# The first expert phase of a macaron block: constant products up to the first gate, token tiles on two DMA queues, and a new order in the first chunk

## The chip, the cores and the metric

The kernel runs on one core of a Trainium2 chip. The metric is the device time of one execution, in microseconds. A core has TensorE (matrix products), VectorE, ScalarE and GpSimd, and SyncE (SP), which issues DMAs; ScalarE can issue DMAs too.

## The reference

A feed-forward block with experts, an attention block, and the same feed-forward block again, each added to the tokens x (4 x 1024 tokens of 256 features):

```python
def moe_forward(x, w_gate_router, w_gate_proj, w_up_proj, w_down_proj):
    scores = jnp.einsum('bsd,ed->bse', x, w_gate_router)
    topk_scores, topk_idx = jax.lax.top_k(scores, TOP_K)            # 2 of 8 experts
    topk_probs = jax.nn.softmax(topk_scores, axis=-1)
    weights = jnp.sum(topk_probs[..., None] * jax.nn.one_hot(topk_idx, E, dtype=x.dtype), axis=-2)
    gate = jnp.einsum('bsd,efd->bsef', x, w_gate_proj)              # E * F = 8 * 96 = 768
    up = jnp.einsum('bsd,efd->bsef', x, w_up_proj)
    hidden = jax.nn.silu(gate) * up
    return jnp.einsum('bsef,edf,bse->bsd', hidden, w_down_proj, weights)

x = x + 0.5 * moe(layernorm(x))
x = x + attention(layernorm(x))
x = x + 0.5 * moe(layernorm(x))
```

All is float32. The change touches only the first feed-forward block.

## The kernel before, in words

The tokens stay in SBUF in one tensor `x`, 32 tiles of 128 tokens. `moe_phase` runs twice, as `moe1` (with `load`: it brings in tokens and weights) and as `moe2` (with `store`), with the attention between them. A phase works through eight chunks of 512 tokens (four tiles, `CT = 4`). The 768 hidden features are six blocks of 128 (`FB = 6`).

For a chunk c: VectorE takes the tokens' mean and variance (`statistics`), GpSimd makes 1/sqrt(variance) (`rstd_of`), VectorE writes the normalised tokens `xn` (`normalise`), TensorE transposes them in two halves (`transposes`, `transpose`, L275), ScalarE copies each half to `xt_hi` in a rounded form (`xt_high`, L156) and VectorE writes the rest to `xt_lo` (`xt_low`, L237). Each float32 product is three products of rounded halves (`split_terms`): a gate or an up block is six MATMULs of 128x512 (L304, `product`), one group of the down product 18 of 128x256 (L731, `down`). The weights are split in the same way: for part n ScalarE makes the high half (`weight_high(n)`, L486) and VectorE the low half (`weight_low(n)`, L576). The parts in order are the router, the first gate block, the first up block, the other five gate blocks, the other five up blocks, and the down weights; the names of the numbers are

```python
GATE0_READY, UP0_READY, GATES_READY, UPS_READY = 2, 3, 4, 5
```

so that `weight_low(UPS_READY)` is the down weights.

The router's product of a chunk (`logits`, L284) is copied out by ScalarE (`logits_out`, L160), transposed to tokens by TensorE (`logits_by_token`, L293), searched by VectorE (`top_two`, L247 to L261), made into two probabilities by ScalarE (`pair_weights`) and spread over the features by GpSimd (`token_weights`, `wrep`). TensorE transposes that (`weight`, L317) and so gives `wb_ps`. Per block the chain is: gate and up products, `silu` (ScalarE, L492), `gate_up` (VectorE, L582), `weigh` (VectorE, L588), `hi` (ScalarE, L496), `low` (VectorE, L593). When all six blocks of a chunk have their halves, the chunk's four `down` groups follow; they stand in the next chunk's `chunk()`, after its second block, and `residual` (VectorE, L598) adds each to `x`. The transposes of the chunk after it stand between these groups.

The engines run side by side, each through its own program in the order in which it is written, and wait for one another by semaphores. So the order of the work is the order of the lines in the five engine functions of `moe_phase`; an instruction that waits holds everything behind it on its engine. The first chunk is written out by hand, since there the weights and tokens are still arriving. VectorE's statistics of chunk 1 run in chunk 0; those of chunk 2 run in chunk 1 (`late=True`), and those of a chunk c + 2 in chunk c from there on. `mv` and `rstd` are single buffers. On TensorE chunks 1 to 6 are a loop of three rounds with two chunks in its body, and chunk 7 follows.

Until the first tokens are there TensorE runs 11 products of constants (L770) into a bank that is free. `transposes_by_tile` (L221) then transposes the first chunk tile by tile as the tiles are normalised. The DMA queues: SP issues the four tiles of the first chunk one by one, then the table `iota`, then the second chunk and the down weights, then one chunk at a time, each after the one before has landed. ScalarE issues the identity, the first gate block, the router, the first up block, the other gates and the other ups.

Of the kernel before, what the change touches and what calls it, by code (L numbers as in the profile page):

```python
# [31 lines left out]
P = 128  # L32
# [6 lines left out]
CT = 4  # L39
# [64 lines left out]
class Prep:  # L104
# [111 lines left out]
    def transposes_by_tile(self, pe, banks):  # L216

        for t in range(CT):
# [103 lines left out]
def moe_phase(nc, name, x, consts, w, banks, prep, warm, load=None, store=None, fold=None, after=None):  # L322
# [5 lines left out]
    with ExitStack() as ctx:  # L328
# [52 lines left out]
        if load is not None or store is not None:  # L381
            @block.sync
            def _(sp):
                if load is not None:
                    for t in range(CT):
                        sp.dma_start(x[:, t, :], load["x"][:, t, :]).then_inc(tile_in[t], 16)
                    sp.dma_start(iota[:, :], load["iota"]).then_inc(small_in, 16)
# [26 lines left out]
        def _(pool):  # L414
            if load is not None:
# [6 lines left out]
                for h in range(CT // 2):  # L422
                    prep.rstd_of_pair(pool, h)
                prep.rstd_of(pool, 1)
                prep.token_weights(pool, 0, None)
# [18 lines left out]
            else:  # L444
                for c in range(2, CHUNKS):
                    if c > 2:
                        prep.rstd_of(pool, c)
                    prep.token_weights(pool, c - 1, wb_made)
                    if c == 2:
                        prep.rstd_of(pool, c)  # L450
# [21 lines left out]
        def _(act):  # L472
            if load is not None:
                act.dma_start(ident[:, :], load["ident"]).then_inc(id_in, 16)
                act.dma_start(raw_gu[:, :, 0:P], load["w_gate"][:, :, 0:P]).then_inc(gate_in[0], 16)
                act.dma_start(raw_rt[:, :, :], load["w_router"]).then_inc(rt_in, 16)
# [52 lines left out]
            if load is not None:  # L529
# [4 lines left out]
                weight_high(UP0_READY)  # L534
                silu(0, 0)
                prep.logits_out(act, 0, misc_ps)
                weight_high(GATES_READY)
                prep.pair_weights(act, 0)
                silu(0, 1)
                weight_high(UPS_READY)  # L540
                silu(0, 2)
                prep.xt_high(act, 1, 1, 0, early_ps)
                hi(0, 0, 0)
                prep.xt_high(act, 1, 1, 1, misc_ps)
                hi(0, 0, 1)
                silu(0, 3)
                prep.logits_out(act, 1, misc_ps)
                hi(0, 0, 2)
                hi(0, 0, 3)
                silu(0, 4)  # L550
                prep.pair_weights(act, 1)
                hi(0, 0, 4)
                silu(0, 5)
# [17 lines left out]
        def _(dve):  # L571
# [29 lines left out]
            def chunk(c, par, first, last, late=False):  # L601
# [3 lines left out]
                if late:  # L605
                    prep.statistics(dve, c + 1)
                elif not first and not last:
                    prep.normalise(dve, c + 1)
                elif first:
                    prep.xt_low(dve, c + 1, 1 - par, 0, misc_ps)  # L610
                weigh(c, 0)
                gate_up(c, 1)
                if late:
                    prep.normalise(dve, c + 1)
# [28 lines left out]
            if load is not None:  # L643
# [8 lines left out]
                prep.statistics(dve, 1)  # L652
# [4 lines left out]
                prep.normalise(dve, 1)  # L657
                gate_up(0, 1)
                weigh(0, 0)
                prep.xt_low(dve, 1, 1, 0, early_ps)  # L660
                weigh(0, 1)
# [836 lines left out]
```

## Time and profile before

| | |
|---|---|
| time, median of 3 runs | 667.71 us (665.84 to 668.02) |
| the profiled execution | 668.25 us |
| its span | 666.4 us |
| TensorE busy | 650.6 us, 98% |
| VectorE busy | 453.7 us, 68% |
| ScalarE busy | 242.9 us, 36% |
| GpSimd busy | 120.4 us, 18% |
| mean granted clock of TensorE | 0.992 |

The span is from the first to the last instruction. A time in a row is counted in us from the span's start. A matmul's recorded duration is longer than its share of the engine, as matmuls overlap; the distance from start to start tells what one costs. In a timeline "idle before" is the time that the engine stood still before the row, with the one that released it. `PEclk` is the clock that was granted to TensorE, 1.00 being 2.4 GHz and 0.50 being 1.2 GHz.

### The profile page before, as it was taken

What the parts mean: (1) busy time and instruction counts of PE and PEld (TensorE: products, weight loads), DVE (VectorE), ACT (ScalarE), POOL (GpSimd) and SP (SyncE); (2) the same over time, 40 slices, a digit from 0 to 9 for tenths busy, and PEclk for the clock granted to TensorE, in tenths of its full rate; (3) what the DMA queues carried; (4) which work ended last, traced back from release to release, by engine and by line L of the source; (5) the groups of instructions that cost most, each with busy time, mean ns of one, the idle gap of its engine ahead of it and who ended that gap; (6) DMA issues with size and microseconds to landing.
All of it is one profiled execution on the core that took longest, in us unless ns stands there. A gap on an engine that the chain in (4) does not pass through costs nothing. (4 is left out here: it accounts for less than half of the span.)

```text
span 666.4 us, 11307 instructions
## 1 busy us (share of the span) xinstructions
PE 650.6 (98%) x4051; PEld 563.2 (85%) x4051; DVE 453.7 (68%) x1263; ACT 242.9 (36%) x519; POOL 120.4 (18%) x197
## 2 busy tenths in 40 slices
PE   7989999999999998999999999999999999999998
PEld 4778978889787897999999998887888978889788
DVE  5975666857657466876876857767686666766553
ACT  4422242323323333444444444444232333323321
POOL 2111140313102403321321302101011010100100
PEclk7989999999999999999999999999999999999999
DMA  7480003000000000000000000000000000000101
GB/s 241 134 250 2 1 0 94 0 0 0 0 0 1 1 1 0 2 0 2 0 2 0 2 2 0 2 0 1 33 1 32 0 31 31 0 31 0 33 0 64
DMA packets 17016, 16.67 MB, mean 25 GB/s; under 512 B 1744, under 2 KB 16464, under 8 KB 16976
## 3 DMA queue, kind: packets, MB, share of 16 engines
q1 hardware_dynamic: 15472, 14.51, 6.9%
q10 hardware_dynamic: 1504, 1.65, 0.8%
q8 instruction: 22, 0.36, 0.2%
q14 instruction: 18, 0.15, 0.1%
HBM read 11.96 MB, written 4.19 MB: 24 GB/s over the span
## 5 line engine op out<-in xcount | busy, mean ns | idle before, releaser
L304 PE MATMUL s<-xt_hi,gu_hi 128*128 128x512 f32 x384 | 124.7, 406 | 0.6 <-ACT xt_hi L156 0.6
L304 PE MATMUL s<-xt_lo,gu_hi 128*128 128x512 f32 x384 | 121.4, 397 | 0.0
L304 PE MATMUL s<-xt_hi,gu_lo 128*128 128x512 f32 x384 | 121.0, 396 | 0.0
L582 DVE TENSOR_TENSOR moe_gu<-moe_sg,s 128x512 f32<-128x512 f32 x96 | 65.8, 685 | 79.6 <-PE s L304 47.6
L496 ACT ACTIVATE moe_h_hi<-moe_hid 128x512 fp32r<-128x512 f32 x96 | 60.7, 632 | 157.4 <-DVE moe_hid L588 156.6
L731 PE MATMUL q<-dn_hi,moe_h_hi 128*128 128x256 f32 x384 | 110.6, 288 | 0.8 <-DVE moe_h_lo L593 0.8
L731 PE MATMUL q<-dn_hi,moe_h_lo 128*128 128x256 f32 x384 | 108.5, 283 | 0.0
L731 PE MATMUL q<-dn_lo,moe_h_hi 128*128 128x256 f32 x384 | 108.5, 282 | 0.0
L304 PEld LDWEIGHTS s<-xt_lo,gu_hi 128*128 128x128 f32 x384 | 72.5, 189 | 17.7 <-DVE xt_lo L237 0.3
L304 PEld LDWEIGHTS s<-xt_hi,gu_lo 128*128 128x128 f32 x384 | 72.3, 188 | 17.7
L304 PEld LDWEIGHTS s<-xt_hi,gu_hi 128*128 128x128 f32 x384 | 68.9, 189 | 16.0 <-issue 1.2
L492 ACT ACTIVATE moe_sg<-s 128x512 f32<-128x512 f32 x96 | 56.6, 589 | 54.8 <-PE s L304 50.8
L731 PEld LDWEIGHTS q<-dn_hi,moe_h_hi 128*128 128x128 f32 x384 | 73.1, 190 | 2.0 <-DVE moe_h_lo L593 1.2
L731 PEld LDWEIGHTS q<-dn_lo,moe_h_hi 128*128 128x128 f32 x384 | 73.2, 191 | 0.5
L593 DVE TENSOR_TENSOR moe_h_lo<-moe_hid,moe_h_hi 128x512 fp32r<-128x512 f32 x96 | 69.2, 721 | 6.3 <-ACT moe_h_hi L496 4.7
L731 PEld LDWEIGHTS q<-dn_hi,moe_h_lo 128*128 128x128 f32 x384 | 73.1, 190 | 0.0
L588 DVE TENSOR_TENSOR moe_hid<-moe_gu,q 128x512 f32<-128x512 f32 x96 | 65.5, 683 | 4.5 <-PE q L317 1.2
L598 DVE TENSOR_TENSOR x<-q,x 128x256 f32<-128x256 f32 (+1 forms) x64 | 27.1, 423 | 50.1 <-PE q L731 50.1
L1358 PE MATMUL q<-att_v_hi,att_pt_hi 128*128 128x256 f32 x144 | 43.1, 300 | 0.8 <-DVE att_pt_lo L1204 0.3
L1110 ACT ACTIVATE att_prob<-s,att_bias 128x128 f32<-128x128 f32 (+7 forms) x32 | 23.8, 743 | 52.4 <-DVE att_bias L1196 52.4
L1358 PE MATMUL q<-att_v_lo,att_pt_hi 128*128 128x256 f32 x144 | 40.7, 282 | 0.0
L1358 PE MATMUL q<-att_v_hi,att_pt_lo 128*128 128x256 f32 x144 | 40.6, 282 | 0.0
(203 smaller groups left out, 1058.1 us busy)
## 6 DMA issues: line engine op xcount, KB each, us to landing
x<-in_x SPq DMA_DIRECT2D x7, 512.0 KB, 3.5
out<-x SPq DMA_DIRECT2D x7, 512.0 KB, 2.9
moe_raw_gu<-in_wq SPq DMA_DIRECT2D x3, 512.0 KB, 8.1
moe_raw_gu<-in_proj SPq DMA_DIRECT2D x3, 512.0 KB, 5.1
wq_proj<-in_w_down SPq DMA_DIRECT2D x1, 768.0 KB, 11.5
moe_raw_gu<-in_w_gate ACTq DMA_DIRECT2D x1, 640.0 KB, 7.7
moe_raw_gu<-in_w_up ACTq DMA_DIRECT2D x1, 640.0 KB, 9.6
x<-in_x SPq DMA_DIRECT2D x4, 128.0 KB, 3.1
```

Source lines behind the costliest of these rows:

```text
L304: last = self.nc.tensor.matmul(out, self.w[a][:, k, block_of], b[:, par, k, :], start=i == 0, stop=i == len(terms) - 1)
L492: nc.scalar.activation(sg[:, fb % 2, :], gate_ps[fb % 2], ACT.Silu).then_inc(silu_done, 1)
L496: nc.scalar.activation(h_hi[:, par, fb, :], hid[:, fb % 2, :], ACT.Copy).then_inc(hi_done, 1)
L582: nc.vector.tensor_tensor(gu[:, fb % 2, :], sg[:, fb % 2, :], up_ps[fb % 2], ALU.mult).then_inc(gu_done, 1)
L588: nc.vector.tensor_tensor(hid[:, fb % 2, :], gu[:, fb % 2, :], wb_ps, ALU.mult).then_inc(hid_done, 1)
L593: nc.vector.tensor_tensor(h_lo[:, par, fb, :], hid[:, fb % 2, :], as_f32(h_hi[:, par, fb, :]), ALU.subtract).then_inc(lo_done, 1)
L598: nc.vector.tensor_tensor(x[:, c * CT + k, :], dn_ps[k % 2][:, 0:D], x[:, c * CT + k, :], ALU.add).then_inc(dn_free, 1)
L731: last = nc.tensor.matmul(dn_ps[t % 2][:, 0:D], a[:, par, fb, t * P:(t + 1) * P], w[b][:, fb, :], start=i == 0, stop=i == len(terms) - 1)
L1110: nc.scalar.activation(prob[:, g % 2, 0:n], s_ps[g % 2][:, 0:n], ACT.Exp, bias=bias[:, g % 2:g % 2 + 1], accum_out=total[:, g % 2:g % 2 + ...
L1358: last = nc.tensor.matmul(pv_ps, p[:, k, :], w[:, slot, :], start=k + m == 0, stop=k == i and m == 2)
```

## The change

1. TensorE runs 15 constant products (`run_in`) where it ran 11, and three more after each pair of the first chunk's tiles is transposed.
2. Of the first chunk's tiles, 0 and 2 are issued by SP and 1 and 3 by ScalarE. The identity and the router's weights move from ScalarE's queue to SP's, behind the tiles.
3. ScalarE makes the high half of the other up blocks before it copies the first logits and before the first silu. The copies of the second chunk's transposed tokens come later, and other steps of the first chunk change places with it.
4. VectorE makes the low half of the other up blocks before the first top-two search. The statistics of chunk 1 move behind the first `gate_up`. The statistics of chunk 2 move out of chunk 1 into chunk 0, behind the normalisation of chunk 1. `late` is gone: chunk 1 is an ordinary chunk.
5. TensorE transposes the first chunk's token weights between its third gate and up, and the second chunk's tokens after the fourth block, its logits after the fifth. Chunks 1 and 2 are written out, and the loop runs two rounds.
6. GpSimd makes the first chunk's token weights before the second chunk's `rstd`, and the third chunk's `rstd` before the second chunk's token weights.

```diff
@@ transposes_by_tile: takes the tiles to transpose
-        for t in range(CT):
+        for t in tiles:
@@ sync
-                    for t in range(CT):
+                    for t in range(0, CT, 2):
                         sp.dma_start(x[:, t, :], load["x"][:, t, :]).then_inc(tile_in[t], 16)
+                    sp.dma_start(ident[:, :], load["ident"]).then_inc(id_in, 16)
+                    sp.dma_start(raw_rt[:, :, :], load["w_router"]).then_inc(rt_in, 16)
                     sp.dma_start(iota[:, :], load["iota"]).then_inc(small_in, 16)
@@ gpsimd
                     prep.rstd_of_pair(pool, h)
+                prep.token_weights(pool, 0, None)
                 prep.rstd_of(pool, 1)
-                prep.token_weights(pool, 0, None)
...
                 for c in range(2, CHUNKS):
-                    if c > 2:
-                        prep.rstd_of(pool, c)
+                    prep.rstd_of(pool, c)
                     prep.token_weights(pool, c - 1, wb_made)
-                    if c == 2:
-                        prep.rstd_of(pool, c)
@@ scalar
-                act.dma_start(ident[:, :], load["ident"]).then_inc(id_in, 16)
+                for t in range(1, CT, 2):
+                    act.dma_start(x[:, t, :], load["x"][:, t, :]).then_inc(tile_in[t], 16)
                 act.dma_start(raw_gu[:, :, 0:P], load["w_gate"][:, :, 0:P]).then_inc(gate_in[0], 16)
-                act.dma_start(raw_rt[:, :, :], load["w_router"]).then_inc(rt_in, 16)
...
                 weight_high(UP0_READY)
+                weight_high(GATES_READY)
+                prep.logits_out(act, 0, misc_ps)
                 silu(0, 0)
-                prep.logits_out(act, 0, misc_ps)
-                weight_high(GATES_READY)
+                weight_high(UPS_READY)
                 prep.pair_weights(act, 0)
                 silu(0, 1)
-                weight_high(UPS_READY)
                 silu(0, 2)
-                prep.xt_high(act, 1, 1, 0, early_ps)
                 hi(0, 0, 0)
-                prep.xt_high(act, 1, 1, 1, misc_ps)
                 hi(0, 0, 1)
                 silu(0, 3)
+                prep.xt_high(act, 1, 1, 0, early_ps)
+                prep.xt_high(act, 1, 1, 1, misc_ps)
+                hi(0, 0, 2)
+                silu(0, 4)
                 prep.logits_out(act, 1, misc_ps)
-                hi(0, 0, 2)
                 hi(0, 0, 3)
-                silu(0, 4)
+                silu(0, 5)
                 prep.pair_weights(act, 1)
                 hi(0, 0, 4)
-                silu(0, 5)
                 hi(0, 0, 5)
@@ vector, chunk(): the branches for late are gone
-                if late:
-                    prep.statistics(dve, c + 1)
-                elif not first and not last:
+                if not first and not last:
                     prep.normalise(dve, c + 1)
...
-                if late:
-                    prep.normalise(dve, c + 1)
@@ vector, first chunk
                 weight_low(UP0_READY)
-                prep.statistics(dve, 1)
                 weight_low(GATES_READY)
                 dve.wait_ge(small_in, 16)
                 prep.top_two(dve, 0, misc_ps)
                 gate_up(0, 0)
-                prep.normalise(dve, 1)
+                prep.statistics(dve, 1)
                 gate_up(0, 1)
                 weigh(0, 0)
-                prep.xt_low(dve, 1, 1, 0, early_ps)
                 weigh(0, 1)
+                prep.normalise(dve, 1)
+                prep.statistics(dve, 2)
                 low(0, 0, 0)
                 gate_up(0, 2)
                 weigh(0, 2)
+                low(0, 0, 1)
+                prep.xt_low(dve, 1, 1, 0, early_ps)
                 prep.xt_low(dve, 1, 1, 1, misc_ps)
-                low(0, 0, 1)
-                weight_low(UPS_READY)
                 gate_up(0, 3)
                 low(0, 0, 2)
                 weigh(0, 3)
+                weight_low(UPS_READY)
                 prep.top_two(dve, 1, misc_ps)
...
-                chunk(1, 1, False, False, late=True)
+                chunk(1, 1, False, False)
@@ tensor
-                for _ in range(11):
-                    nc.tensor.matmul(up_ps[1], warm["ones"][:, 0:P], warm["ones"], start=True, stop=True)
+                run_in(15)
                 pe.wait_ge(id_in, 16)
-                prep.transposes_by_tile(pe, (misc_ps, banks["q"][0][:, :]))
+                for t in range(0, CT, 2):
+                    prep.transposes_by_tile(pe, (misc_ps, banks["q"][0][:, :]), (t, t + 1))
+                    run_in(3)
...
                 gate(0, 0, 2)
+                weight(0, 0)
                 up(0, 0, 2)
+                gate(0, 0, 3)
+                up(0, 0, 3)
                 prep.transposes(pe, 1, 0, early_ps)
-                weight(0, 0)
                 pe.wait_ge(prep.gap_done, 1)
                 prep.transpose(1, 1, misc_ps)
-                gate(0, 0, 3)
-                up(0, 0, 3)
+                gate(0, 0, 4)
+                up(0, 0, 4)
                 prep.logits(pe, 1, 1, misc_ps)
-                gate(0, 0, 4)
+                gate(0, 0, 5)
                 prep.logits_by_token(pe, 1, misc_ps)
-                up(0, 0, 4)
-                hidden(0, 0, 5)
+                up(0, 0, 5)
+                chunk(1, 1, False, False)
+                chunk(2, 0, False, False)
...
-            with pe.Fori(0, (CHUNKS - 2) // 2) as j:
+            with pe.Fori(0 if load is None else 1, (CHUNKS - 2) // 2) as j:
```

How the instructions stand, at three places. In the rows, `s` and `q` are PSUM banks (`s` those of gate and up, `q` the others), and the brackets hold the semaphores that an instruction waits for.

TensorE, from the start of the program to the first gate, as the difference from before:

```order
-L770 MATMUL s<-warm_ones 128x512 x10
+L766 MATMUL s<-warm_ones 128x512 x14
 L221 MATMUL q<-ident,xn 128x128 [waits prep1_xn_done,moe1_id_in]
 L221 MATMUL q<-ident,xn 128x128
 L221 MATMUL q<-ident,xn 128x128 [waits prep1_xn_done]
 L221 MATMUL q<-ident,xn 128x128
+L766 MATMUL s<-warm_ones 128x512 x3
```

The constant products grow from 11 to 15, and three stand behind the second tile's transposes; the same follows once more behind the fourth tile's, ahead of the first gate.

ScalarE, from its copies of the first tokens to the silu of the first block, as the difference from before (`gu_hi` 128x2x640 is the high half of the other gates, and then of the other ups; `lg_t` the logits):

```order
 L156 ACTIVATE xt_hi<-q 128x512 [waits prep1_xt_made] x2
-L486 ACTIVATE gu_hi<-moe_raw_gu 128x2x640 [waits moe1_gates_in]
-L492 ACTIVATE moe_sg<-s 128x512 [waits prep1_gate_made]
+L485 ACTIVATE gu_hi<-moe_raw_gu 128x2x640 [waits moe1_gates_in]
+L485 ACTIVATE gu_hi<-moe_raw_gu 128x2x640 [waits moe1_ups_in]
 L160 ACTIVATE lg_t<-q 16x512 [waits prep1_lg_made]
-L486 ACTIVATE gu_hi<-moe_raw_gu 128x2x640 [waits moe1_ups_in]
+L491 ACTIVATE moe_sg<-s 128x512 [waits prep1_gate_made]
```

The copy of the other ups, with its wait for their transfer, moved from behind the logits' copy to ahead of it, and the silu behind it.

VectorE, in the first chunk, from the first block's `gate_up` to the third block's, in the changed kernel:

```order
L581 TENSOR_TENSOR moe_gu<-moe_sg,s 128x512 [waits prep1_up_made,moe1_silu_done]
L178 BN_STATS stats<-x 128x6 [waits x_in]
L178 BN_STATS stats<-x 128x6 x3
L72 MEMSET spare 128x1 [waits prep1_statstep]
L181 BN_AGGR mv<-stats 128x2 x4
L581 TENSOR_TENSOR moe_gu<-moe_sg,s 128x512 [waits prep1_up_made,moe1_silu_done]
L587 TENSOR_TENSOR moe_hid<-moe_gu,q 128x512 [waits moe1_gu_done,moe1_wb_made] x2
L231 TENSOR_SCALAR xn<-x,mv,rstd 128x256 [waits prep1_xt_made,prep1_rstd_done]
L231 TENSOR_SCALAR xn<-x,mv,rstd 128x256 x3
```

Behind these rows the four kinds of the statistics stand once more, for the third chunk. Before, the second chunk's statistics stood between the two low halves of the other weights, and the third's in the second chunk.

## Rows read from the trace of the kernel before

**Rows 1.** The page, busy time of each engine, its share of the span and instructions.

```profile
PE 650.6 (98%) x4051; PEld 563.2 (85%) x4051; DVE 453.7 (68%) x1263; ACT 242.9 (36%) x519; POOL 120.4 (18%) x197
```

**Rows 2.** Windows: stretch, length, then busy time per engine, granted clock, DMA share, GB/s.

```profile
9.30:15.40 6.10, 5.70 (x14) 3.58 (x15) 4.81 (x13) 3.67 (x6) 0.34 (x2) 0.50 0.91 300
26.50:27.90 1.40, 0.05 (x2) 0.04 (x2) 1.38 (x3) 0.00 (x0) 0.00 (x0) 1.00 0.16 56
43.20:45.20 2.00, 0.05 (x1) 0.00 (x0) 1.75 (x6) 0.41 (x1) 0.56 (x1) 1.00 1.07 343
46.10:49.50 3.40, 3.40 (x19) 3.40 (x18) 1.98 (x5) 1.11 (x2) 0.00 (x0) 0.52 0.75 236
```

**Rows 3.** The chain that ended last: start, us, what, number of instructions.

```profile
639.86 11.20 PE s L304 x48
```

**Rows 4.** Timeline of TensorE, the first three chunks.

```profile
1.31 4.47 PE L770 MATMUL s<-warm_ones 128*128 128x512 bf16 x11 [1.31 <-POOL warm_ones L417]
...
9.70 1.19 PE L304 MATMUL s<-xt_hi,gu_hi 128*128 128x512 f32 x2 [0.57 <-ACT xt_hi L156]
...
27.86 0.64 PE L284 MATMUL q<-xt_hi,rt 128*16 128x512 f32 x2 [1.35 <-DVE xt_lo L237]
...
40.97 0.28 PE L731 MATMUL q<-dn_hi,moe_h_hi 128*128 128x256 f32 x1
...
45.23 0.66 PE L275 MATMUL q<-ident,xn 128*128 128x128 f32 x4 [1.98 <-DVE xn L231]
...
54.07 0.63 PE L304 MATMUL s<-xt_hi,gu_hi 128*128 128x512 f32 x2
...
72.75 0.28 PE L731 MATMUL q<-dn_hi,moe_h_hi 128*128 128x256 f32 x1
...
82.18 0.62 PE L304 MATMUL s<-xt_hi,gu_hi 128*128 128x512 f32 x2
```

**Rows 5.** Timeline of VectorE, first and second chunk.

```profile
17.53 0.22 DVE L247 TENSOR_REDUCE lg<-q 128x32 f32<-128x64 f32 x1
...
19.37 0.68 DVE L582 TENSOR_TENSOR moe_gu<-moe_sg,s 128x512 f32<-128x512 f32 x1
19.96 2.12 DVE L231 TENSOR_SCALAR xn<-x,mv,rstd 128x256 f32<-128x256 f32 x4
...
28.32 1.75 DVE L576 TENSOR_TENSOR dn_lo<-wq_proj,dn_hi 128x1536 fp32r<-128x1536 f32 x1
...
37.48 0.69 DVE L588 TENSOR_TENSOR moe_hid<-moe_gu,q 128x512 f32<-128x512 f32 x1
...
40.56 1.40 DVE L178 BATCH_NORM_STATS2 stats<-x 128x6 f32<-128x256 f32 x4
...
42.29 0.66 DVE L588 TENSOR_TENSOR moe_hid<-moe_gu,q 128x512 f32<-128x512 f32 x1
...
43.79 1.38 DVE L231 TENSOR_SCALAR xn<-x,mv,rstd 128x256 f32<-128x256 f32 x4 [0.25 <-POOL rstd L132]
```

**Rows 6.** Timeline of ScalarE, first chunk.

```profile
7.71 0.42 ACT L486 ACTIVATE gu_hi<-moe_raw_gu 128x256 fp32r<-128x256 f32 x1 [1.45 <-DMA moe_raw_gu<-in_w_up]
8.96 1.09 ACT L156 ACTIVATE xt_hi<-q 128x512 fp32r<-128x512 f32 x2 [0.83 <-PE q L221]
...
14.34 0.59 ACT L160 ACTIVATE lg_t<-q 16x512 f32<-16x512 f32 x1 [1.11 <-PE q L284]
14.84 1.25 ACT L486 ACTIVATE gu_hi<-moe_raw_gu 128x1280 fp32r<-128x1280 f32 x1
```

**Rows 7.** DMA issues on both queues; the last row: KB and us from issue to landing.

```profile
0.74 1.81 SPq L386 DMA_DIRECT2D x<-in_x  x4
...
13.04 18.81 SPq L389 DMA_DIRECT2D x<-in_x  x6
...
3.22 0.49 ACTq L479 DMA_DIRECT2D moe_raw_gu<-in_w_up  x1
...
moe_raw_gu<-in_w_up ACTq DMA_DIRECT2D x1, 640.0 KB, 9.6
```

More of the change, by code:

```diff
@@ L214, in normalise_by_tile, with transposes_by_tile @@
                                          buf["rstd"][:, k:k + 1], ALU.subtract, ALU.mult).then_inc(self.xn_done, 1)
-    def transposes_by_tile(self, pe, banks):
-        for t in range(CT):
+    def transposes_by_tile(self, pe, banks, tiles):
+        for t in tiles:
             pe.wait_ge(self.xn_done, t + 1)
@@ L599, in residual, with chunk @@
                                         ALU.add).then_inc(dn_free, 1)
-            def chunk(c, par, first, last, late=False):
+            def chunk(c, par, first, last):
                 gate_up(c, 0)
@@ L767, in _, with run_in @@
             if load is not None:
+                def run_in(n):
+                    for _ in range(n):
+                        nc.tensor.matmul(up_ps[1], warm["ones"][:, 0:P], warm["ones"], start=True, stop=True)
                 pe.wait_ge(warm["ones_set"], 1)
-                for _ in range(11):
-                    nc.tensor.matmul(up_ps[1], warm["ones"][:, 0:P], warm["ones"], start=True, stop=True)
+                run_in(15)
                 pe.wait_ge(id_in, 16)
-                prep.transposes_by_tile(pe, (misc_ps, banks["q"][0][:, :]))
+                for t in range(0, CT, 2):
+                    prep.transposes_by_tile(pe, (misc_ps, banks["q"][0][:, :]), (t, t + 1))
+                    run_in(3)
                 product(gate_ps[0], slice(0, P), 0, {
```

## The prediction, made before the change was run

> **What bounds the kernel now.** I read the busy shares of the engines first, then the stages by window, then the timelines of the stage where the stages differ. TensorE is busy for 98% of the span [rows 1], so only its waits and its clock can give anything back. Both lie in the first 54 us. At the full clock a product of the gate or up kind takes 11.20 / 48 = 0.233 us [rows 3]; in the stretch 9.3 to 15.4 the granted clock is 0.50, the 1.2 GHz level, and 14 matmuls fill 5.70 us [rows 2]. The constant products before it (11 in 4.47 us) end at 5.8 and TensorE then has little but short transposes until the first gate at 9.70 [rows 4]. There are two further holes: 1.4 us before 27.86, where the second chunk's router product waits for VectorE's lower part of the transposed tokens, and 1.98 us before 45.23, where the transposes of the third chunk wait for VectorE's normalised tokens [rows 2, 4]. The first hole left the clock at 1.00. The second was followed by 3.4 us at 0.52 [rows 2]. From the first down product to the next gate the second chunk takes 54.07 - 40.97 = 13.10 us, the third 82.18 - 72.75 = 9.43 us [rows 4]: hole and lost clock together cost 3.67 us, of which 1.98 is the hole and 1.69 the clock. After that every chunk repeats, and nothing of it is edited.
>
> **Start, tokens on two queues.** Before, SP issues four token tiles in 1.81 us [rows 7]; ScalarE's copy of the transposed tokens starts at 8.96 [rows 6] and the first gate 0.74 us later [rows 4]. With two tiles on each queue the last issue ends 1.81 / 2 = 0.9 us sooner. If the data keep that, the chain shortens from 8.96 to 8.06, but ScalarE's copy of the first up block, which waits for its transfer, starts at 7.71, takes 0.42 [rows 6] and stands ahead of it on the engine: 8.15, and the first gate at 8.9. The other bound: two tiles of 128 KB now go ahead of the gate and up blocks on ScalarE's queue, and identity (64 KB) and router (8 KB) leave it. In the worst case everything behind them there comes 1.0 us later (256 - 72 = 184 KB, at half of the 300 GB/s of [rows 2] 1.2 us, less 0.2 since the router's many small pieces leave too, a choice). I take the transfers as unchanged, since the bytes ahead of the last weight block over both queues are the same, and keep 1.0 us for the range. What the trace shows of the queues is in the 0.91 share of all DMA engines over 9.3 to 15.4 [rows 2]: they are shared and nearly full. The Trainium skill (Trainium Kernel Development and Optimization, Key Constraints) says that DMAs of several queues run on the same 16 engines and that issuing from several "only saves the sequencer's issue time". By that rule the sum is the one below, at best; with a bandwidth of its own for each queue, as an estimate, the last weights would land up to 4.8 us sooner and the new wait of 1.5 us below would not exist, for some -6.4 us. The trace's shared load agrees with the rule.
>
> **Constant products.** Four more before the transposes and two times three between them. At the full clock they cost 0.22 us each (half of the 0.43 of [rows 4]), so 10 cost 2.2 us, at half clock 4.3. Before, the engine has the 3.9 us between 5.8 and 9.70 for eight short transposes, and the holes around these take most of the new products. If the clock stays up, as I expect with the holes filled, they delay nothing. If it is down, the first gate comes at about 1.3 + 21 x 0.43 + 1.2 for the transposes = 11.5 instead of 9.70; as the next part shows the weights would hide most of that.
>
> **The first chunk's order.** The last weight block (the rest of up) is issued at 3.22 and lands 9.6 us later, at 12.8 [rows 7]. Before, ScalarE copies it at 14.84, behind the copy of the router's logits at 14.34 [rows 6], because TensorE at half clock is late. Now it is copied at 12.85, takes 1.25, and the logits' copy (0.59) stands behind it: 14.1 to 14.7. TensorE, at full clock, has done the gate, logits and up products from 8.9 by 13.2 (16 x 0.233 = 3.7, and 0.6 of waits for the transposed tokens) and waits 1.5 us for those logits: a **new wait**, and the gate and up products of the second block queue behind it. VectorE takes the lower part of the block after 14.15 in 1.4 us and starts its top-two search at 15.65, against 17.53 [rows 5]: 1.9 us sooner.
>
> From there VectorE is the longer chain. Up to the last weighing of the chunk it has 18 operations of 512 columns at 0.60 from start to start (19.37 to 19.96), two top-two searches at 1.84 (17.53 to 19.37), two sets of statistics at 1.73 (40.56 to 42.29), one normalisation at 1.38 and the down weights' lower part at 1.75, less some 0.07 of overlap each [rows 5]: 10.8 + 3.68 + 3.46 + 1.31 + 1.68 = 20.9, so the last weighing ends at 15.65 + 20.9 + 0.1 = 36.65. Before it ends at 37.48 + 0.69 = 38.17 and the first down product starts 2.80 us later, through ScalarE's copy, the next silu and two VectorE operations [rows 4, 5]. So 39.45; I add 0.35 for small waits in a chain of 24 links and take 39.8, which is **-1.2 us** against 40.97. TensorE alone would need, from 15.1, 14 products of 1.40, 0.9 for logits and 2.0 for five sets of transposes: 37.6, so it has about 2 us of waits in this part, in several holes (1.35 before). Bounds of the term: -1.5 (no small waits, rest as above) and 0 (weights 1.0 us late, and a stretch at half clock).
>
> **The third chunk's statistics.** They were run at 40.56 in the second chunk, with GpSimd's root behind them, and the normalisation started at 43.79 and was waited for until 45.23 [rows 4, 5]. Now they run in the first chunk (counted above, 1.73), GpSimd's root stands ahead of its token weights, so that it isn't queued behind a wait for the second chunk's top two, and the normalisation is VectorE's third step of the second chunk, about 39.1 to 40.4. The transposes that need it come after one down group of 2.1 us, at 41.9: 1.5 us to spare. The data are there: SP asks for this chunk's tokens at 13.04 [rows 7]. The hole and the lost clock both go: **-3.67 us**. Bounds: -1.98 (hole gone, clock lost elsewhere) and -3.67.
>
> TensorE's code of the next two chunks is written out rather than entered as a loop; the same instructions in the same order, priced at zero, with the rival below.
>
> **Sum.** -1.2 - 3.67 = -4.87 us. The profiled execution took 668.25 us (span 666.4), 0.54 above the median 667.71 of the runs shown. 668.25 - 4.87 = 663.4. A measurement of this kernel tells 0.3%, 2.0 us, from no change, so faster means below 665.7.
>
> **Rivals.**
> - *Late weights, and the clock falls in the new wait.* The wait of 1.5 us lies between the hole of 1.4 us that kept the clock and the one of 2.0 us that was followed by its fall [rows 2]; with weights 1.0 us late it is 2.5. That shifts VectorE's chain by 1.0, and the half clock costs 1.7, of which the 2 us of slack in TensorE hide about 0.9. 663.4 + 1.0 + 0.8 = 665.2, between 664.4 and 666.1. For it: the DMA engines are full then. Against: the bytes ahead are the same over both queues.
> - *The hole in the second chunk moves.* VectorE is the longer chain, so if its first chunk grows by over 1.5 us (a normalisation beside GpSimd took 2.12 us in the first chunk, not 1.38 [rows 5]), the transposes wait again, and the clock goes with them: 668.25 - 1.2 = 667.1, no difference to be measured. Against: the normalisation moved ahead of the weighing and its statistics are 15 us old by then.
> - *All of it comes, a little more.* No small waits, weights 0.4 us sooner, and the level of the median rather than of the profiled run: 668.25 - 5.6 - 0.54 = 662.1.
> - *Slower: fetching TensorE's written-out code.* Its program grows by two chunks; were one fetch to queue behind the loads that fill the DMA engines at 43 to 45 (share 1.07 [rows 2]), TensorE would stand for up to the 9.6 us that a load takes to land [rows 7]: 663.4 + 9.6 = 673.0. It decides from 6.9 us on (4.9 gained, 2.0 to be seen). Against: the loop body before holds both chunks too and is first run in that same stretch, with no hole but the one that VectorE's row explains.
>
> **How the numbers follow.** Forecast 63% (662.3 to 664.7), late weights 17% (two thirds of it still below 665.7), moved hole 9%, more than expected 8%, slower 3%. Faster: 0.63 + 0.12 + 0.08 = 0.83. Same: 0.05 + 0.09 = 0.14. Slower 0.03. The range from 661.6 to 666.3 takes in the forecast, the late weights and the larger gain, and leaves out the moved hole, the slower case and tails, under 2 in 10.
>
> **What would show it.** Clock at 1.00 from the first gate on, no stretch at 0.5; the first gate near 8.9; a hole of about 1.5 us before the first logits by token, ended by ScalarE's copy; top two at about 15.65; the first down product near 39.8; no hole before the third chunk's transposes; the next gate at 39.8 + 9.43 = 49.2 against 54.07; from there all rows shifted by one amount. Wrong would be: the up block's last transfer landing after 13.8, a granted clock of 0.5 in the first 50 us, or VectorE idle for more than 1 us in all between 16 and 36.

## The result, and the profile after

| | before | changed |
|---|---|---|
| median | 667.03 us (665.84 to 668.02, 4 runs) | 662.09 us (661.45 to 662.48, 4 runs) |
| the profiled execution | 668.25 us | 662.00 us |
| its span | 666.4 us | 660.2 us |

The ratio is 0.9926, with a 95% interval of 0.9905 to 0.9946: faster by 4.9 us, more than the 0.3% that can be told from no change. The forecast was 663.4 us in 661.6 to 666.3. The two profiled executions differ by 6.25 us, more than the medians do; the runs of the kernel before, further down, tell why.

The windows of the changed kernel, in the columns of [rows 2]:

```profile
9.30:15.40 6.10, 5.77 (x26) 3.81 (x26) 4.78 (x13) 4.63 (x5) 0.00 (x0) 1.00 0.90 303
38.40:40.60 2.20, 2.17 (x18) 2.17 (x19) 2.20 (x6) 0.29 (x1) 0.00 (x0) 1.00 1.09 300
40.60:47.90 7.30, 7.30 (x64) 7.30 (x64) 4.63 (x9) 2.06 (x4) 0.00 (x0) 1.00 0.92 293
```

Over the same stretch of 6.1 us TensorE now runs 26 matmuls at a granted clock of 1.00, where it ran 14 at 0.50 [rows 2]. The four down groups of the first chunk are at 1.00 as well, with no hole of 2 us and no stretch at 0.52. The timeline of TensorE, the rows that answer to [rows 4]:

```profile
1.31 5.45 PE L766 MATMUL s<-warm_ones 128*128 128x512 bf16 x15 [1.31 <-POOL warm_ones L419]
6.60 0.60 PE L221 MATMUL q<-ident,xn 128*128 128x128 f32 x4
7.04 0.81 PE L766 MATMUL s<-warm_ones 128*128 128x512 bf16 x3
7.68 0.60 PE L221 MATMUL q<-ident,xn 128*128 128x128 f32 x4
8.12 0.81 PE L766 MATMUL s<-warm_ones 128*128 128x512 bf16 x3
8.96 0.89 PE L304 MATMUL s<-xt_hi,gu_hi 128*128 128x512 f32 x2
...
13.70 0.42 PE L293 MATMUL q<-ident,lg_t 16*128 16x16 f32 x4 [0.23 <-ACT lg_t L160]
...
27.48 0.64 PE L284 MATMUL q<-xt_hi,rt 128*16 128x512 f32 x2 [0.65 <-DVE xt_lo L237]
...
38.44 0.39 PE L727 MATMUL q<-dn_hi,moe_h_hi 128*128 128x256 f32 x1 [0.15 <-DVE moe_h_lo L592]
...
40.66 0.60 PE L275 MATMUL q<-ident,xn 128*128 128x128 f32 x4
...
47.92 0.63 PE L304 MATMUL s<-xt_hi,gu_hi 128*128 128x512 f32 x2
```

From 1.31 to the first gate no row has an idle time before it in brackets. The first down product comes at 38.44 (before 40.97, 2.53 us sooner), the gate behind the four down groups at 47.92 (54.07, 6.15 sooner). The rest of the program keeps that lead: the spans differ by 6.2. VectorE and ScalarE, answering to [rows 5] and [rows 6]:

```profile
13.20 1.49 DVE L575 TENSOR_TENSOR gu_lo<-moe_raw_gu,gu_hi 128x1280 fp32r<-128x1280 f32 x1 [0.97 <-ACT gu_hi L485]
14.61 0.22 DVE L247 TENSOR_REDUCE lg<-q 128x32 f32<-128x64 f32 x1
...
21.84 1.40 DVE L178 BATCH_NORM_STATS2 stats<-x 128x6 f32<-128x256 f32 x4
...
37.09 0.69 DVE L581 TENSOR_TENSOR moe_gu<-moe_sg,s 128x512 f32<-128x512 f32 x1 [0.59 <-ACT moe_sg L491]
37.70 0.68 DVE L592 TENSOR_TENSOR moe_h_lo<-moe_hid,moe_h_hi 128x512 fp32r<-128x512 f32 x1
38.30 1.38 DVE L231 TENSOR_SCALAR xn<-x,mv,rstd 128x256 f32<-128x256 f32 x4
```

```profile
11.90 1.27 ACT L485 ACTIVATE gu_hi<-moe_raw_gu 128x1280 fp32r<-128x1280 f32 x1 [1.19 <-DMA moe_raw_gu<-in_w_up]
13.07 0.57 ACT L160 ACTIVATE lg_t<-q 16x512 f32<-16x512 f32 x1
```

ScalarE's copy of the last up weights starts when they land, 11.90. VectorE's first top-two search starts at 14.61, and from there no row of that engine has idle time before it until the one at 37.09.

### The profile page after: what moved, and what is told of

Its sections match the earlier page's. It is cut to its first block and busy times, and to the rows that moved or that the text cites. A ratio compares the mean times of both kernels' runs of the same rounds, so it can differ in the third digit from the quotient of the medians.

```text
span 660.2 us, 11305 instructions
## 1 busy us (share of the span) xinstructions
PE 648.8 (98%) x4061; PEld 561.1 (85%) x4061; DVE 452.4 (69%) x1263; ACT 243.1 (37%) x519; POOL 120.4 (18%) x197
```

## The experiments

Times of a comparison are medians over the runs of one series, in which the kernels were timed beside the kernel before. That kernel has medians of 666.76 (29 runs, the series of the first four kernels), 667.49 (11 runs, the second four) and 667.00 (11 runs, the last four). Absolute times of different series are compared only where the difference is over 1 us.

Each execution also has its mean granted clock on record, and in the profiled ones it tells which stretches at half clock they hold. The mean is 0.992 where there are two, a long one at the start (8.7 to 15.5 us) and a short one in the second chunk (46.2 to 49.6): the kernel before, in two of its three profiles. It is 0.995 with the long one alone (the third profile of the kernel before, and the moved statistics alone), 0.997 with one short one alone (the constant products alone, the queues alone, the statistics back, all but the new order), and 0.999 or 1.000 with none. Of the executions without a profile only the mean is known, so what is said below of their stretches is inferred from it.

### The constant products alone

The kernel before with

```diff
-                for _ in range(11):
-                    nc.tensor.matmul(up_ps[1], ...)
+                run_in(15)
...
+                for t in range(0, CT, 2):
+                    prep.transposes_by_tile(pe, (misc_ps, banks["q"][0][:, :]), (t, t + 1))
+                    run_in(3)
```

> The kernel before with the constant products alone (15, then 3 and 3). Theory: they keep the granted clock at 1.00 through the first gate, and the hole of 1.98 us and the half clock in the second chunk stay. So about 1.4 us sooner at the copy of the last up weights and 1.0 to 1.5 us in all. Rival, the weights' landing alone decided the start: 0.0 to -0.3 us, and the clock at 1.00 buys nothing.

Measured: 665.63 against 666.76, ratio 0.9977 (0.9965 to 0.9990), -1.1 us by the medians. The windows of its start:

```profile
9.00:15.00 6.00, 5.88 (x26) 3.39 (x25) 4.90 (x14) 4.71 (x6) 0.00 (x0) 1.00 0.78 272
```

The clock is at 1.00 in the first gates and the copy of the last up weights starts at 13.39 (before 14.84). The first down product is at 39.66, 1.3 us sooner, and the hole of 2.0 us in the second chunk is still there, with half clock behind it. As the theory said. By the mean clocks none of its twelve executions has the long stretch at the start, which 13 of the 29 of the kernel before have; four have a short one.

### The queues alone

```diff
@@ sync
-                    for t in range(CT):
+                    for t in range(0, CT, 2):
                         sp.dma_start(x[:, t, :], load["x"][:, t, :]).then_inc(tile_in[t], 16)
+                    sp.dma_start(ident[:, :], load["ident"]).then_inc(id_in, 16)
+                    sp.dma_start(raw_rt[:, :, :], load["w_router"]).then_inc(rt_in, 16)
...
@@ scalar
-                act.dma_start(ident[:, :], load["ident"]).then_inc(id_in, 16)
+                for t in range(1, CT, 2):
+                    act.dma_start(x[:, t, :], load["x"][:, t, :]).then_inc(tile_in[t], 16)
...
-                act.dma_start(raw_rt[:, :, :], load["w_router"]).then_inc(rt_in, 16)
```

> The kernel before with the tokens on two queues and the identity and router on SP's. Theory: tokens 0.8 to 1.0 us sooner, last up weights landing near 11.9 (12.8 before), but the clock at 0.50 from about 8.6 to 15.4 still, so the last up weights' copy waits for TensorE's logits: -0.3 to -0.8 us in all. Rival, the queues alone carry the gain at the start: -2.5 us.

Measured: 665.44 against 666.76, ratio 0.9969 (0.9954 to 0.9983), -1.3 us: more than the 0.3 to 0.8 expected. The step that failed is the clock. TensorE's start and a window:

```profile
5.91 0.67 PE L221 MATMUL q<-ident,xn 128*128 128x128 f32 x4
7.15 0.76 PE L221 MATMUL q<-ident,xn 128*128 128x128 f32 x4 [0.57 <-DVE xn L213]
8.58 0.90 PE L304 MATMUL s<-xt_hi,gu_hi 128*128 128x512 f32 x2 [0.67 <-ACT xt_hi L156]
```

```profile
9.00:15.00 6.00, 5.90 (x27) 3.99 (x27) 5.45 (x14) 3.62 (x4) 1.09 (x1) 1.00 0.92 314
```

The tokens are ready so soon that the first transposes follow the 11 constant products with no hole, and the two holes left, 0.57 and 0.67 us, did not cost the clock. By the mean clocks one of the twelve executions has the long stretch. The tokens' queues and the constant products are two ways to the same thing, a start at full clock.

### The moved statistics alone

```diff
                 weigh(0, 1)
+                prep.statistics(dve, 2)
                 low(0, 0, 0)
...
-                chunk(1, 1, False, False, late=True)
+                chunk(1, 1, False, False)
```

and GpSimd's order for it.

> The kernel before with the third chunk's statistics moved into the first chunk (behind the second weighing), the second chunk an ordinary one, and GpSimd's order for it. Theory: hole and half clock of the second chunk go (-3.67 us against the profiled execution before), the statistics' 1.73 us come onto VectorE's chain of the first chunk (+0.5 to +1.7): -2 to -3 us. Rival, the hole only moves to the first down product: -0.5 us or less.

Measured: 667.12 against 666.76, ratio 0.9997 (0.9985 to 1.0008): nothing gained by the medians. The expectation was wrong and the rival right in its time, though the hole moved to another place than the rival named:

```profile
27.03 0.66 DVE L590 TENSOR_TENSOR moe_h_lo<-moe_hid,moe_h_hi 128x512 fp32r<-128x512 f32 x1
27.61 0.68 DVE L579 TENSOR_TENSOR moe_gu<-moe_sg,s 128x512 f32<-128x512 f32 x1
28.39 0.69 DVE L585 TENSOR_TENSOR moe_hid<-moe_gu,q 128x512 f32<-128x512 f32 x1
29.00 0.68 DVE L237 TENSOR_TENSOR xt_lo<-q,xt_hi 128x512 fp32r<-128x512 f32 x1
```

```profile
29.73 0.64 PE L284 MATMUL q<-xt_hi,rt 128*16 128x512 f32 x2 [3.04 <-DVE xt_lo L237]
```

The statistics push VectorE's lower part of the second chunk's tokens back by 1.9 us (27.12 to 29.00), and the router's product of that chunk, which waits for it, stands in the old order behind the fourth block's gate and up. The hole of 1.35 us [rows 4] becomes 3.04. The first down product is at 42.84 instead of 40.97, the gate after the down groups at 52.22 instead of 54.07: the holes add up to nearly the same (3.04 us against 1.35 + 1.98), and what the profiled execution gains is the stretch at half clock, which the kernel before does not lose in all its runs.

There is more in the mean clocks: 0.995 in ten of the twelve executions and 0.992 in two. So all twelve seem to have the long stretch at the start, as the profiled one has:

```profile
9.30:15.40 6.10, 5.54 (x15) 3.44 (x15) 4.80 (x13) 3.56 (x6) 0.56 (x2) 0.54 0.87 293
```

Of the kernel before only 13 of 29 have it, and their median is 668.38, 1.3 us above this kernel's. Nothing in the edit touches the start, and why all twelve had the stretch was not found. So the medians of this pair compare unlike executions, and that the move alone is worth nothing is not shown; that it leaves the holes nearly as long as they were is.

### All but the new order

The kernel before with the three edits above together, and the old order of the first chunk on all engines. TensorE's second and third chunks are in the loop again too, where the changed kernel has them written out.

> The kernel before with constant products, queues and moved statistics, but the first chunk's old order on all engines. Theory: the new order is worth what it takes from the start of the first top-two search (14.61 in the changed kernel); with the old order ScalarE copies the last up weights behind the first silu and logits, TensorE at full clock, so the search starts 0.5 to 1.0 us later: +0.3 to +1.5 us against the changed kernel. Rival, the order carries most of the gain: +2.5 us or more.

Measured: 664.12 against 667.49, ratio 0.9951 (0.9937 to 0.9966). The changed kernel's ratio is 0.9926 and, timed again, 0.9932, so the order is worth 0.19 to 0.25%, 1.3 to 1.7 us, at or over the upper end expected. The two intervals touch, but in the same series all runs of the kernel with the earlier statistics (below, as fast as the changed one) lie under 663.1, and all of this one over 663.9. The hole of 3.04 us is there again, and in this execution (665.88, the slowest of five) it was followed by a stretch at half clock:

```profile
25.00:29.00 4.00, 1.17 (x5) 0.68 (x6) 3.90 (x10) 0.03 (x1) 1.58 (x2) 1.00 0.56 182
29.00:32.50 3.50, 3.50 (x12) 2.42 (x11) 3.41 (x10) 1.71 (x4) 0.00 (x0) 0.51 0.49 152
```

In the new order two more products (the fifth block's gate and up) stand ahead of the second chunk's router product, and TensorE waits 0.65 us there. The search for the top two starts at 15.86 with the old order and 14.61 with the new, but half of that is the weights, which landed at 12.5 here and at 11.9 there. In the kernel without constant products (next) they landed at 12.5 as well, and with the new order its search starts at 15.24, 0.6 us sooner. Writing out TensorE's chunks has not been run alone; from the first down product to the next gate are 9.42 us with the loop here (42.39 to 51.81) and 9.48 written out, so it shows no price there.

### The changed kernel without its constant products

`run_in(15)` back to 11, and the two `run_in(3)` gone.

> The changed kernel with 11 constant products and none between the transposes. Theory: the clock falls to 0.50 near 8.6 and the first gates run at half clock; the last up weights land at 11.9 in either case, so the logits' copy becomes late by about 1.5 us: +0.8 to +1.8 us against the changed kernel. Rival, the constants cost what they save: within 0.3 us of it.

Measured: 662.67, ratio 0.9922 (0.9905 to 0.9938), against 0.9926 and 0.9932 for the changed kernel: the same. The theory fell, the rival stands: with the tokens early the clock stays at 1.00 without them (windows 5 to 9 and 9 to 15 both 1.00). The gate comes at 8.45 instead of 8.96, half a microsecond sooner, and the time goes into a wait for the logits (the last weights landed at 12.5 in this execution):

```profile
PE q L293 <- ACT lg_t L160: 1.4, 1, 1.4
```

### The changed kernel with the old queues

> The changed kernel with the DMA queues of before. Theory: last up weights land at 12.8 again instead of 11.9, the first top-two search starts 1.0 us later (near 15.6, as the blind forecast had it), and the first logits wait 1 us more: +0.8 to +1.2 us against the changed kernel. Rival, only the tokens' tiles matter: the gate 0.7 us later and the last weights unchanged.

Measured: 663.06, ratio 0.9937 (0.9924 to 0.9950). The point estimate is 0.3 to 0.7 us above the changed kernel's and the intervals overlap, so a gain of the queues inside the changed kernel isn't shown. The theory of the last weights fell: they were copied at 11.99, not 12.8. The gate is at 9.81, not 8.96, as the rival had it, but that isn't shown to be the queues' doing. The constant products, the first two tiles' normalisation and the first gate, here and then in the kernel with the filled hole (further down), which has the new queues:

```profile
1.31 6.23 PE L764 MATMUL s<-warm_ones 128*128 128x512 bf16 x15 [1.31 <-POOL warm_ones L417]
6.61 0.70 DVE L213 TENSOR_SCALAR xn<-x,mv,rstd 128x256 f32<-128x256 f32 x2
9.81 0.90 PE L304 MATMUL s<-xt_hi,gu_hi 128*128 128x512 f32 x2
```

```profile
1.31 6.30 PE L776 MATMUL s<-warm_ones 128*128 128x512 bf16 x15 [1.31 <-POOL warm_ones L419]
5.69 0.74 DVE L213 TENSOR_SCALAR xn<-x,mv,rstd 128x256 f32<-128x256 f32 x2 [0.32 <-POOL rstd L204]
9.81 0.90 PE L304 MATMUL s<-xt_hi,gu_hi 128*128 128x512 f32 x2
```

In both the constant products ended 0.8 us later than in the changed kernel (6.30 us against 5.45), and the gate came at the same time with tokens 0.9 us apart. What the queues do give shows at the tokens: the first two tiles are normalised from 6.4 to 7.0 in the six traces with the old queues and from 5.3 to 5.7 in the eight with the new. Over the traces the landing of the last up weights wanders with either set of queues: issue plus time to landing gives 12.8, 12.8, 12.2, 11.9, 12.4 and 11.7 with the old ones and 11.9, 11.8, 12.5, 12.5, 12.4, 11.8, 11.4 and 11.9 with the new, 12.3 and 12.0 in the mean. The row of the DMA issues in one execution of the kernel before, in a second one of it, and in the changed kernel (the last number is the time from issue to landing):

```profile
moe_raw_gu<-in_w_up ACTq DMA_DIRECT2D x1, 640.0 KB, 9.2
```

```profile
moe_raw_gu<-in_w_up ACTq DMA_DIRECT2D x1, 640.0 KB, 8.5
```

```profile
moe_raw_gu<-in_w_up ACTq DMA_DIRECT2D x1, 640.0 KB, 8.7
```

### The statistics back in the second chunk

The changed kernel with `statistics(dve, 2)` and the late normalisation in the second chunk again.

> The changed kernel with the third chunk's statistics back in the second chunk (and the late normalisation, and GpSimd's order for it). Theory: the hole of about 2 us before the third chunk's transposes comes back, with a stretch of about 3.4 us near half clock behind it in at least some executions: +1.0 to +3.0 us against the changed kernel (VectorE's chain in the first chunk is 1.73 us shorter, the hole 2.0 and the clock 1.7 longer). Rival, statistics in either chunk are the same: 0 us.

Measured: 664.22 (663.33 to 665.48), ratio 0.9952 (0.9938 to 0.9967): 0.20 to 0.26% above the changed kernel, 1.3 to 1.7 us, as expected. Three of its six executions have a mean clock of 1.000 (663.3 to 664.1) and three of 0.997 (664.4 to 665.5): even with the clock kept it is over a microsecond above the changed kernel, and the fall adds some 1.5. The hole is 2.15 us and the clock falls behind it in the profiled execution:

```profile
42.22 1.11 PE L275 MATMUL q<-ident,xn 128*128 128x128 f32 x4 [2.15 <-DVE xn L231]
```

```profile
40.00:42.00 2.00, 0.07 (x1) 0.00 (x0) 1.75 (x5) 0.61 (x1) 0.75 (x1) 1.00 1.06 338
42.00:46.00 4.00, 3.78 (x19) 3.78 (x20) 2.99 (x6) 1.12 (x2) 0.00 (x0) 0.57 1.10 353
```

### The hole filled with constant products

```diff
+                    if load is not None and isinstance(c, int) and c == 1 and t == 0:
+                        pe.wait_ge(silu_done, FB + 1)
+                        for _ in range(8):
+                            nc.tensor.matmul(gate_ps[0], warm["ones"][:, 0:P], warm["ones"], start=True, stop=True)
```

on top of the kernel with the statistics back, ahead of the third chunk's transposes.

> The kernel with the statistics back in the second chunk (664.22), and eight constant products, some 1.7 us at full clock, in the hole ahead of the third chunk's transposes. They compute nothing that is used. Theory: the hole's second cost is the clock, so with TensorE busy it stays at 1.00: the next gate 1.5 to 1.7 us sooner than 51.02 in the profile, and the median 0.5 to 1.0 us lower, as only some executions lose the clock; the spread shrinks. Rival, the clock falls for another reason or the constants delay the transposes: median the same or higher.

Measured: 663.63 (663.17 to 663.84), ratio 0.9945 (0.9926 to 0.9964). The clock:

```profile
40.00:42.00 2.00, 1.79 (x9) 0.66 (x8) 1.76 (x5) 0.63 (x1) 0.79 (x1) 1.00 1.09 348
42.00:46.00 4.00, 3.73 (x32) 3.74 (x33) 3.37 (x7) 1.12 (x2) 0.00 (x0) 1.00 1.07 337
```

From the first down product (37.74) to the next gate (49.62) are 11.88 us, against 51.02 - 37.70 = 13.32 without the filling: 1.44 us, a little under the 1.5 expected. In the same 4 us TensorE runs 32 matmuls instead of 19. Six runs lie within 0.67 us, those without the filling within 2.15. The medians' difference, 0.6 us, is inside the intervals, so on the median it is not shown. All six runs have a mean clock of 1.000, against three of six without the filling: what a filled hole would give, though six runs could come so by chance too. The trace shows the price, 1.44 us, and that the filling cost no time that can be seen, as the runs without it that kept the clock took 663.3 to 664.1. That the filling is what kept the clock is likely and not proven.

### The kernel before, twice more

> The kernel before once more, for its profile. Theory: its executions fall into two groups, near 666.4 and near 668.2, and the lower one lacks the half clock behind the hole of the second chunk (1.7 us). So a time near 666.4 comes with the clock at 1.00 at 43 to 50, and one near 668.2 with 0.50. Rival: the groups come from the first gates or from DMA landings, and the stretch at 0.50 is there in both.

> As the run before it: a second profile of the kernel before, to meet the other group if the first does not.

Measured: 668.31 and 667.38. The windows of the first and then of the second:

```profile
43.00:46.00 3.00, 1.04 (x9) 0.83 (x9) 2.75 (x8) 0.63 (x1) 0.81 (x1) 1.00 1.09 351
46.00:50.00 4.00, 4.00 (x23) 4.00 (x22) 2.49 (x5) 1.11 (x2) 0.00 (x0) 0.57 0.42 134
```

```profile
43.00:46.00 3.00, 1.03 (x10) 0.83 (x9) 2.75 (x7) 0.63 (x1) 1.22 (x2) 1.00 1.02 322
46.00:50.00 4.00, 4.00 (x35) 4.00 (x35) 2.93 (x6) 1.12 (x2) 0.00 (x0) 1.00 0.00 0
```

The same hole, and behind it 23 matmuls at 0.57 in one execution and 35 at 1.00 in the other. So the loss of the clock behind this hole is there in some executions only. But it does not make the two groups, as the theory had it. The second run kept the clock behind the hole and was still not near 666.4: it has the long stretch at the start (0.55 from 9.30 to 15.40), and its tokens were late, so that the first transposes waited 2.11 us and the first gate came at 10.45, 0.8 us after that of the first run.

The 29 runs of one series lie at 666.1 to 667.0 (16 of them) and 667.2 to 669.2 (13). The mean clock sorts them: it is 0.997 (14) or 1.000 (2) in the faster group, and 0.992 (9) or 0.995 (4) in the slower. By the reading above the slower group is the one with the long stretch at the start, the rival's first gates, and 23 of the 29 have a short stretch, in either group. Within the slower group the short one costs 1.3 us (median 668.62 against 667.33). No execution of the faster group was profiled, so where its short stretch lies is not shown.

### The second chunk's statistics earlier

```diff
                 weight_low(UP0_READY)
+                prep.statistics(dve, 1)
                 weight_low(GATES_READY)
...
                 gate_up(0, 0)
-                prep.statistics(dve, 1)
                 gate_up(0, 1)
```

> The changed kernel with the second chunk's statistics in VectorE's hole ahead of the last up weights' low half (12.2 to 13.2 in the changed kernel). Theory, VectorE is the longer chain: 0.97 us of hole is filled, top two 0.75 later, first down product 0.7 to 1.0 us sooner: -0.5 to -1.0 us against the changed kernel. Rival, TensorE's order or the second up product's wait decides: 0 to +0.5 us.

Measured: 662.47, ratio 0.9927 (0.9914 to 0.9940), the changed kernel again: no gain, the rival's case. VectorE's hole of 0.97 us is filled, and another one opens:

```profile
19.54 1.28 DVE L587 TENSOR_TENSOR moe_hid<-moe_gu,q 128x512 f32<-128x512 f32 x2 [1.21 <-PE q L317]
```

The later search makes GpSimd's token weights and their transposes late, and without the statistics between `gate_up(0, 0)` and the first weighing nothing covers that leg. The first down product is at 38.63 against 38.44.

### The changed kernel, timed beside them

> The changed kernel itself, timed beside the next ones. Theory: 662.1 us as before, all executions within 1.2 us of each other, since no hole of 2 us is left that could cost the clock. Against it the kernel with the old queues (663.06 in its own call) would stand 0.5 to 1.0 us higher; if this one too comes out near 663.0, the queues are worth nothing.

Measured: 662.60 (661.51 to 663.15), ratio 0.9932 (0.9913 to 0.9951). The six runs spread over 1.6 us rather than 1.2, all at a mean clock of 1.000, so this spread is not the clock's. By this the kernels without constants, with the old queues, and with the early statistics can't be told from the changed one.

## Why the prediction was right, and where its steps were off

The main step held: hole and lost clock in the second chunk, 3.67 us in the profiled execution. From the first down product to the next gate the changed kernel takes 47.92 - 38.44 = 9.48 us, against 13.10 before and the 9.43 forecast: -3.62. The third chunk's transposes have no wait. But the same edit alone gained nothing by the medians, and its holes were nearly as long as before (3.04 us against 3.33): the statistics need room in the first chunk, and the new order makes it. The prediction booked the 1.73 us of statistics on VectorE's chain and did not name the place, the second chunk's router product, at which the old order would have turned them into a hole.

The term of the first chunk was mis-sized: -1.2 us was forecast, -2.53 measured, outside its own bounds of -1.5 to 0. Two things make up the difference. The last up weights landed at 11.9 instead of 12.8, which moves the search from 15.65 to 14.61, 1.0 us (0.1 of it a slip of the forecast, whose own 14.15 + 1.4 is 15.55). It was a step that took one execution's landing for the kernel's: over the traces it varies from 11.4 to 12.8. And the 0.35 us added for small waits did not come: from the search to the first down product 23.83 us, with the forecast 23.80 before the addition. In this the last weighing ended 21.3 us after the search (21.0 forecast), and the leg from it to the first down product took 2.5 (2.8 forecast).

The first gate was forecast at 8.9 and came at 8.96. That was the right number by a different way: the up block landed sooner (its copy was over by 7.1, not 8.13) and the products of the constants held the last transposes back to 7.68. That they delay nothing was wrong by half a microsecond (8.45 without them), hidden behind the wait for the logits, and by more where they took longer (9.81 with the 15 in 6.30 us). The new wait was forecast at 1.5 us and was 0.23 in this execution (the logits' copy was over 1.1 us sooner than forecast, and TensorE 0.3 us later), 1.4, 1.1 and 0.8 in three relatives in which the gate came sooner or the weights later; it never cost the clock.

The rival of late weights and a falling clock didn't happen; in no trace with the new queues did the weights land later than 12.5. The moved hole did not happen in the changed kernel, and when the statistics moved without the order a hole did move, though to the router's product and not back to the transposes. TensorE's written-out code showed no hole. The rule of the Trainium skill (Trainium Kernel Development and Optimization, Key Constraints) on queues that share 16 engines bears out: with either set of queues the last weights landed in nearly the same span of times (11.7 to 12.8 and 11.4 to 12.5), and what the queues gave was the first two tiles normalised about 1 us sooner, near the 0.95 us by which their issue became shorter (1.81 to 0.86).

The sum against the profiled run: 668.25 - 2.53 - 3.62 = 662.1, and it took 662.00. Against the median the change gives 4.9 us and not 6.2, since the profiled run before was one of those that lose the clock twice: by the mean clocks 26 of the 51 timed beside the experiments have the long stretch at the start, and 39 a short one. The forecast took both losses whole from that one profile. That its -4.87 us is also the difference of the medians is luck: the term of the first chunk was 1.3 us too small, and the level that it started from, 668.25, was 1.2 us above the median.

## What to carry to other kernels

A hole on TensorE has two prices, its own length and a stretch at half clock that may follow, and the second comes in some executions only: read it as a spread in the runs, and do not book it whole from one profile. The mean granted clock of each run tells more than its time: a median over runs that lost the clock more or less often can hide what an edit does. Moving work off the place where it is waited for gains only if the place that it goes to has room: check who waits there for what stands behind it, since here the same move left the holes nearly as long as they were without the new order, and was worth 1.3 to 1.7 us with it. Filler of a fixed count has no fixed length. Where two edits cure one loss, as the constant products and the early tokens do for the clock at the start, each alone shows a gain and each taken away shows none.

## What the runs showed of the hardware that was not expected

The landing of one transfer of 640 KB, issued at 3.2 us with the DMA engines full, varied between 11.4 and 12.8 us over fourteen executions, and with it everything behind it. A hole of 3.0 us ahead of the router's product left the clock at 1.00 in one profiled execution (the one with the moved statistics alone) and was followed by 3.5 us at 0.51 in another (all but the new order); holes of about 2 us (1.97, and 1.95 to 2.15) did both as well. No hole of 1.5 us or less in these traces was followed by a fall, unless it was one of several in a row, as around the first transposes of the kernel before. The same 15 constant products took from 4.8 to 6.3 us, in eight traces: at the full clock they stand 0.22 us apart, and the first of them about 0.43, like the gate products at 0.50 (14 in 6.1 us [rows 2]), until a moment that differed from one execution to the next. The granted clock of the windows reads 1.00 there all the same, so the distance is what tells.
